# A two-layer graph kernel: one stream of adjacency chunks over four buffers, asked for by SP alone

## The chip, the cores and the metric

One core of one Trainium2 chip. The metric is the device time of one execution in microseconds (us), from the first to the last instruction with the little that lies around them; lower is better. The kernel before takes 2912.93 us, the median of 3 runs (2908.44 to 2913.75). DVE is VectorE, ACT ScalarE, POOL GpSimd, PE TensorE and SP SyncE.

## The reference

`x` is 8192 x 128, `adj` 8192 x 8192 (256 MiB in float32, never symmetric in its values). Two graph layers follow each other, each with a residual and a layer norm:

```python
messages = x @ W_msg + b_msg
gates = sigmoid(messages @ W_q @ (messages @ W_k).T / sqrt(128) + gate_bias) * adj * adj
agg = gates @ messages
upd = relu(concat([x, agg], 1) @ W_upd + b_upd)
x1 = layernorm(x + (layernorm(upd) * gamma + beta))
d = rsqrt(sum(adj + I, 1))
z = ((adj + I) * d[:, None] * d[None, :]) @ x1 @ W1 + b1
out = layernorm(x1 + relu(z))
```

The second layer needs the whole of `x1` times `d` (called y here) before a column of `adj` can be multiplied by it, so parts of `adj` are read twice.

## The kernel before

**Chunks and tiles.** `adj` is read in chunks of 512 rows by 1024 columns (2 MB), each by four DMAs of 512 KB, one for a quarter of the columns, which lands in 32 of the 128 partitions (`load_chunk`, L267). A chunk is cut into four tiles (v = 0 to 3). DVE transposes a tile in blocks into one of the `adjT` buffers, a ring of RING = 8 (`turn`, L924, the transpose at L937).

**Steps.** The work is written out by hand as 512 gate steps, in eight ranges of 64 (a range is 1024 rows of the output), and a tail of 56 steps with work. One gate step turns one tile into gates: PE computes logits (six matmuls, L789), ACT the sigmoid (L618) and the square of the tile (L614), DVE the product (`gate`, L944), PE the aggregate (four matmuls, L804); POOL adds up the degrees (L438, L440). PE asks for the logits of step g + 1 in step g and waits for the product of step g - 1. In this text 3.24 is step 24 of range 3.

**Hops.** A hop tile adds y of one column, times a tile of `adj`, into `hop_ps` (L829 for v = 0 and 2; for v = 1 and 3 the tile is first split in a high half on ACT, L625, and a low half on POOL, L444, and takes six matmuls, L836). Where the column's y exists already, the hop is done with the gate tile itself (a fused hop: range rg has 8 of them per earlier column, at its end). The others are hop-only tiles, whose chunk is read again: `add_range` (L108) gives range rg the 2 rg chunks of column rg - 1, tile by tile, evenly over the steps from HOP_START = 32 to 63. Range 7 keeps 12 of its 14 chunks for the tail, which has 112 hop tiles, two a step. A visit (the four tiles of a chunk) ends with `add_hop` on DVE (L946), from one of the two halves of `hop_ps`.

**The middle stage.** At the start of each range the column just finished goes through update, norms and y over some 22 steps (`MID`, L35); it has SP load 512 KB of transposed x and four pieces of x (`load_cols`, L339). Its staging tiles are views of the hop buffers (`mid_tiles`, L206).

**The order of each queue.** Each engine runs its own list in step order. DVE in step s does the product of s, closes visits, and then turns tiles up to LEAD = 5 ahead of the first tile of step s + 1 (`turn_to`, L1020). A transpose whose chunk has not landed therefore holds up every product behind it.

**Buffers and requests.** Gate chunks have two buffers (`nat_g`), hop-only chunks two others (`nat_h`). When a chunk's last tile has been turned, the next-but-one chunk of the same kind is loaded: SP asks for quarters 0 and 1 (L383 to L387), ACT for quarters 2 and 3, the latter in ACT's own order, behind the square of the chunk's last tile (`next_chunk`, L585). The first two hop chunks of a range are asked for by SP in steps 24 and 28, all four quarters at once (`first0`, `first1`, L399 to L403), since the middle stage holds the buffers until then. ACT also asks for k, m and q (L562, L568, L573): 1.5 MB of k and m every eight steps. In range 0 the buffers `nat_h` hold the prologue's tiles (L201 to L203), and SP stores and loads for the prologue between the chunks (`keep_chunk`, L318; `load_x`, L313).

**The tail and the end.** In the tail, chunks come through the two `nat_h`, and the final stage uses `nat_g`: SP loads x1 (`load_res`, L354) and stores the output (`store_out`, L361), each of which waits first.

```python
def turn_to(limit, step):
    while due[0] < min(limit, len(tiles)) and (due[0] < RING or until[due[0] - RING] <= step):
        turn(tiles[due[0]])
        due[0] += 1
```

Of the kernel before, what the change touches and what calls it, by code (L numbers as in the profile page):

```python
# [56 lines left out]
@dataclass  # L57
class Visit:
# [9 lines left out]
class Plan:  # L68
    def __init__(self):
        self.tiles, self.gates, self.hops, self.splits, self.visits = [], [], [], [], []  # L70
        self.hops_of, self.tiles_of = [], []
        self.chunks = ([], [])
        self.chunk_range = []
# [12 lines left out]
    def tile(self, block, col, v, hop_only, step):  # L86
        stream = self.chunks[hop_only]
        if v == 0:
            stream.append((block, col))
            if hop_only:  # L90
                self.chunk_range.append(min(step // RANGE, NC - 1))
        t = Tile(len(self.tiles), block, col, v, len(stream) - 1, hop_only)
        self.tiles.append(t)
        self.tiles_of[step].append(t)
        return t

# [11 lines left out]
    def add_range(self, rg):  # L108
# [5 lines left out]
        placed = 0  # L114
        for at in range(RANGE):
# [30 lines left out]
def build(nc, x, adj, W_msg, b_msg, W_q, W_k, gate_bias, W_upd, b_upd, ln_gamma, ln_beta, W1, b1, out):  # L146
# [14 lines left out]
    with ctx:  # L161
# [9 lines left out]
        nat_g = [sb(f"nat_g{n}", [P, C, CW // A]) for n in range(2)]  # L171
        nat_h = [sb(f"nat_h{n}", [P, C, CW // A]) for n in range(2)]
# [11 lines left out]
        agg_col = sb("agg_col", [P, CW])  # L184
        ident = sb("ident", [P, P])
# [10 lines left out]
        def part(nat, i):  # L196
            return nat[:, 4 * i:4 * i + 4, :].rearrange("p a b -> p (a b)")

        in_h = [part(nat_h[n // 4], n % 4) for n in range(8)]
        in_g = [part(nat_g[n // 4], n % 4) for n in range(8)]  # L200
# [5 lines left out]
        def mid_tiles(c):  # L206
            return in_g if c == NC - 1 else in_h

        y_rows = agg_col[:, :]
        f_res, f_t, f_o = in_g[0:2], in_g[2:4], in_g[4:6]  # L210
# [7 lines left out]
        g_in, h_in = sems("g_in0", "g_in1"), sems("h_in0", "h_in1")  # L218
# [48 lines left out]
        def load_chunk(eng, hop_only, n, parts=(0, 2, 1, 3)):  # L267
            block_, col = plan.chunks[hop_only][n]
# [283 lines left out]
        def _(act):  # L552
# [141 lines left out]
            for step in range(STEPS):  # L694
# [391 lines left out]
```

## Time and profile before

| | |
|---|---|
| median of 3 runs | 2912.93 us |
| the profiled execution, its own time | 2913.92 us |
| its span, first to last instruction | 2912.0 us |
| PE busy, mean granted clock | 90%, 0.949 |
| DVE, ACT, POOL busy | 59%, 50%, 72% |
| DMA | 588.29 MB, mean 202 GB/s |
| of it on SP's queue (q1), on ACT's (q10) | 288.53 MB, 298.09 MB |
| PE idle before the logits, for the product of DVE | 92.8 us |
| DVE waiting for chunks, gate and hop | 203.2 us, 118.0 us |

A group of the profile names an engine, a line, the operation and what it writes and reads. An idle time is put down to what ended it. The granted clock is a share of the full TensorE clock. DMA busy shares above 1 arise where packets of one DMA engine overlap. By the products of DVE (L944), range 0 ends at 315, range 1 at 568, then 850, 1153, 1487, 1851, 2246 and 2573 us; the rest is the tail.

### The profile page before, as it was taken

The numbers are of one execution on the slowest core, as the hardware profiler recorded it, in microseconds if no ns is written. First come the engines' busy times: TensorE is split into PE (matmuls) and PEld (weight loads), VectorE is DVE, ScalarE is ACT, GpSimd is POOL, SyncE is SP. The second block draws the span as 40 slices with busy tenths as digits, with TensorE's granted clock in tenths as the row PEclk, the third lists the DMA queues.
The fourth block names the chain that finished last, engine by engine and source line by source line (L and its number), as shares of the span: only waits on it lengthen the run. The fifth ranks groups of instructions, "written<-read, shape, count | busy, mean of one in ns | idle before, by whom it ended". The sixth has DMA issues, their size and how long they took to land. (4 is left out here: it accounts for less than half of the span.)

```text
span 2912.0 us, 26379 instructions
## 1 busy us (share of the span) xinstructions
PE 2616.8 (90%) x8326; PEld 1579.8 (54%) x8326; DVE 1714.6 (59%) x1873; ACT 1463.0 (50%) x1668; POOL 2092.8 (72%) x1817
## 2 busy tenths in 40 slices
PE   7889979998999899979998899989999989998664
PEld 4555545654665466546665565645555546654433
DVE  5555757665756665656666465655656545556553
ACT  4555655564556454644456444554444645533333
POOL 4666686786878677867878677787776877776554
PEclk9999989999999999989999999999999999999887
DMA  9888999889978997799989999798998786689993
GB/s 229 216 210 216 235 227 210 192 198 232 233 178 205 242 226 173 183 233 218 204 173 239 207 214 192 180 211 186 220 212 180 178 210 167 137 182 240 214 206 75
DMA packets 494688, 588.29 MB, mean 202 GB/s; under 512 B 18387, under 2 KB 453334, under 8 KB 494550
## 3 DMA queue, kind: packets, MB, share of 16 engines
q1 hardware_dynamic: 269974, 288.53, 45.6%
q10 hardware_dynamic: 224576, 298.09, 43.0%
q8 instruction: 66, 1.08, 0.2%
q14 instruction: 72, 0.59, 0.1%
HBM read 548.54 MB, written 38.01 MB: 201 GB/s over the span
## 5 line engine op out<-in xcount | busy, mean ns | idle before, releaser
L789 PE MATMUL lg<-q_sb,k_sb 128*128 128x512 f32 x3072 | 1011.7, 465 | 95.4 <-DVE sq L944 92.8
L944 DVE TENSOR_TENSOR sq<-lg,sq 128x1024 f32<-128x1024 f32 x512 | 622.2, 1215 | 791.8 <-ACT lg L618 791.3
L618 ACT ACTIVATE lg<-lg,gb_col 128x1024 f32<-128x1024 f32 x512 | 556.7, 1087 | 920.6 <-PE lg L789 895.8
L804 PE MATMUL acc<-sq,m_sb 128*128 128x512 f32 x2048 | 994.9, 609 | 0.0
L444 POOL TENSOR_TENSOR adj_lo<-adjT,adj_hi 128x1024 fp32r<-128x1024 f32 x256 | 605.7, 2376 | 388.4 <-ACT adj_hi L625 388.1
L789 PEld LDWEIGHTS lg<-q_sb,k_sb 128*128 128x128 f32 x3072 | 590.5, 193 | 450.2 <-issue 224.8
L937 DVE STREAM_TRANSPOSE adjT<-nat_g 128x1024 f32<-128x1024 f32 x512 | 627.2, 1229 | 211.1 <-DMA nat_g<-in_adj 203.2
L438 POOL TENSOR_TENSOR degp<-degp,adjT 128x512 f32<-128x512 f32 x496 | 636.1, 1283 | 96.2 <-DVE adjT L937 53.9
L440 POOL TENSOR_TENSOR degp<-degp,adjT 128x512 f32<-128x512 f32 x496 | 635.4, 1281 | 38.9
L804 PEld LDWEIGHTS acc<-sq,m_sb 128*128 128x128 f32 x2048 | 400.0, 197 | 366.8 <-issue 333.8
L614 ACT ACTIVATE sq<-adjT 128x1024 f32<-128x1024 f32 x512 | 538.2, 1051 | 18.7 <-issue 8.4
L829 PE MATMUL hop_ps<-adjT,y_f 128*128 128x512 f32 x1024 | 497.7, 615 | 50.3 <-DVE sT L956 32.4
L836 PE MATMUL hop_ps<-adj_hi,y_s 128*128 128x512 f32 x1024 | 383.6, 423 | 35.1 <-POOL adj_lo L444 35.1
L937 DVE STREAM_TRANSPOSE adjT<-nat_h 128x1024 f32<-128x1024 f32 x288 | 345.1, 1218 | 118.0 <-DMA nat_h<-in_adj 118.0
L625 ACT ACTIVATE adj_hi<-adjT 128x1024 fp32r<-128x1024 f32 x256 | 265.2, 1050 | 285.8 <-PE hop_ps L836 211.4
L829 PEld LDWEIGHTS hop_ps<-adjT,y_f 128*128 128x128 f32 x1024 | 198.9, 197 | 219.6 <-issue 162.1
L836 PEld LDWEIGHTS hop_ps<-adj_hi,y_s 128*128 128x128 f32 x1024 | 194.5, 190 | 112.2 <-POOL adj_lo L444 58.8
L836 PE MATMUL hop_ps<-adj_lo,y_s 128*128 128x512 f32 x512 | 201.7, 394 | 0.0
L836 PEld LDWEIGHTS hop_ps<-adj_lo,y_s 128*128 128x128 f32 x512 | 97.5, 190 | 32.4 <-issue 13.8
L956 DVE TENSOR_TENSOR sT<-hop_ps,sT 128x512 f32<-128x512 f32 x114 | 77.4, 679 | 18.2 <-PE hop_ps L836 16.2
L640 ACT ACTIVATE nat_g<-nat_g,nmr,rstd 128x128 f32<-128x128 f32 x72 | 28.8, 480 | 109.6 <-POOL nmr L490 109.6
L424 POOL TENSOR_TENSOR nat_h<-nat_h 128x1024 fp32r<-128x1024 f32 x7 | 16.7, 2379 | 81.4 <-ACT nat_h L601 81.4
(98 smaller groups left out, 722.8 us busy)
## 6 DMA issues: line engine op xcount, KB each, us to landing
nat_g<-in_adj SPq DMA_DIRECT2D x260, 512.0 KB, 8.4
nat_g<-in_adj ACTq DMA_DIRECT2D x252, 512.0 KB, 6.8
nat_h<-in_adj SPq DMA_DIRECT2D x172, 512.0 KB, 9.9
nat_h<-in_adj ACTq DMA_DIRECT2D x116, 512.0 KB, 9.6
k_sb<-k_split ACTq DMA_DIRECT2D x56, 1024.0 KB, 10.2
m_sb<-messages ACTq DMA_DIRECT2D x56, 512.0 KB, 9.4
y_s<-y_split SPq DMA_DIRECT2D x21, 512.0 KB, 12.6
k_split<-k_sb SPq DMA_DIRECT2D x8, 1024.0 KB, 5.4
```

The source lines that it names most:

```text
L438: nc.gpsimd.tensor_tensor(to, to, first, ALU.add).then_inc(deg_done, 1)
L440: nc.gpsimd.tensor_tensor(to, to, second, ALU.add).then_inc(deg_done, 1)
L444: nc.gpsimd.tensor_tensor(adj_lo[t.split % SPLIT][:, :], adjT[t.n % RING][:, :], adj_hi[t.split % SPLIT][:, :].bitcast(F32), ALU.subtract) ...
L614: nc.scalar.activation(sq[g % SQR][:, :], adjT[t.n % RING][:, :], ACT.Square).then_inc(squared, 1)
L618: nc.scalar.activation(lg[g % 2][:, :], lg[g % 2][:, :], ACT.Sigmoid, bias=gb_col[:, :], scale=float(D) ** -0.5).then_inc(probs, 1)
L625: nc.scalar.activation(adj_hi[t.split % SPLIT][:, :], adjT[t.n % RING][:, :], ACT.Copy).then_inc(hi_done, 1)
L789: last = nc.tensor.matmul(lg[g % 2][:, bank(slot)], k_sb[j % 2][:, kp, tile_at(2 * t.v + slot)], q_sb[:, qp, bank(h)], start=(kp == 0 and ...
L804: last = nc.tensor.matmul(acc[:, bank(h)], m_sb[j % 2][:, tile_at(2 * t.v + slot)], sq[g % SQR][:, bank(slot)], start=(at in (0, V) and sl ...
L829: last = nc.tensor.matmul(to, y_f[n][:, tile_at(t.v + slot)], adjT[t.n % RING][:, bank(slot)], start=(t.v == 0 and slot == 0), stop=False)
L836: last = nc.tensor.matmul(to, y_s[n][:, yp, tile_at(t.v - 1 + slot)], half[:, bank(slot)], start=False, stop=(t.v == V - 1 and slot == 1 a ...
L937: nc.vector.transpose(adjT[t.n % RING][:, :].rearrange("p (k c s) -> p k c s", k=2, s=BLK), nat[t.chunk % 2][:, :, 2 * t.v * BLK:(2 * t.v ...
L944: nc.vector.tensor_tensor(sq[g % SQR][:, :], lg[g % 2][:, :], sq[g % SQR][:, :], ALU.mult).then_inc(gated, 1)
```

## The change

All chunks, gate and hop-only, form one stream in the order of their first tiles, and chunk n uses buffer n mod 4 of four buffers `nat` (in range 0 only two of them, n mod 2, since the other two hold the prologue's tiles). A chunk is loaded when the last tile of the chunk that had its buffer before (`then`) has been turned; SP asks for all four quarters, ACT for none. The middle stage and the final stage get tiles of their own (`rows_sb`, `res_sb`; `m_sb` and `sq` in the final stage), so `first0` and `first1` go. RING is 6, LEAD 3, and hop-only tiles are spread over steps 24 to 63. The rule for the half of `hop_ps` that a hop-only visit uses now goes by the step in which the visit ends.

```diff
-RING = 8
+RING = 6
 SPLIT = 2
 SQR = 4
-LEAD = 5
-HOP_START = 32
+LEAD = 3
+HOP_START = 24
 KEPT_BACK = 12
 SPLIT_V = (1, 3)
+NAT = 4
+EARLY = 2 * NC
...
-           yhi=18, ylo=18, keep=19, yt=20, yadd=21, first0=24, first1=28)
+           yhi=18, ylo=18, keep=19, yt=20, yadd=21)
...
+    def add_chunk(self, block, col):
+        n = len(self.chunks)
+        buf = n % 2 if n < EARLY else n % NAT
+        older = [m for m, ch in enumerate(self.chunks) if ch.buf == buf]
+        if older:
+            assert self.tiles[self.chunks[older[-1]].last].v == V - 1
+            self.chunks[older[-1]].then = n
+        self.chunks.append(Chunk(block, col, buf, len(older), len(self.tiles)))
...
+        turned_over = V * 2 * (NC - rg)
+        due = [max(0, at + 1 - HOP_START) * len(units) // (RANGE - HOP_START) for at in range(RANGE)]
...
-            upto = len(units) * max(0, at + 1 - HOP_START) // (RANGE - HOP_START)
-            for b, c, w in units[placed:upto]:
-                self.hop(self.tile(b, c, w, True, step), step, 1 if rg + q // 2 >= NC else b % 2)
-            placed = upto
+            for n in range(placed, due[at]):
+                b, c, w = units[n]
+                ends = next(i for i in range(RANGE) if due[i] > n + V - 1 - w)
+                self.hop(self.tile(b, c, w, True, step), step, 1 if ends >= turned_over else b % 2)
+            placed = due[at]
...
-        nat_g = [sb(f"nat_g{n}", [P, C, CW // A]) for n in range(2)]
-        nat_h = [sb(f"nat_h{n}", [P, C, CW // A]) for n in range(2)]
+        nat = [sb(f"nat{n}", [P, C, CW // A]) for n in range(NAT)]
...
+        rows_sb, res_sb = sb("rows_sb", [P, CW]), sb("res_sb", [P, CW])
...
-        f_res, f_t, f_o = in_g[0:2], in_g[2:4], in_g[4:6]
+        f_res, f_t, f_o = ([t[:, :] for t in three] for three in (m_sb, sq[0:2], sq[2:4]))
...
-        def load_chunk(eng, hop_only, n, parts=(0, 2, 1, 3)):
-            block_, col = plan.chunks[hop_only][n]
-            nat, came = (nat_h if hop_only else nat_g)[n % 2], (h_in if hop_only else g_in)[n % 2]
+        def load_chunk(eng, n, parts):
+            ch = plan.chunks[n]
             for a in parts:
-                src = adj[block_ * RB:(block_ + 1) * RB, col * CW + a * (CW // A):col * CW + (a + 1) * (CW // A)]
-                eng.dma_start(nat[a * BLK:(a + 1) * BLK, :, :],
-                              src.rearrange("(c s) w -> s c w", s=BLK)).then_inc(came, DMA)
+                src = adj[ch.block * RB:(ch.block + 1) * RB, ch.col * CW + a * (CW // A):ch.col * CW + (a + 1) * (CW // A)]
+                eng.dma_start(nat[ch.buf][a * BLK:(a + 1) * BLK, :, :],
+                              src.rearrange("(c s) w -> s c w", s=BLK)).then_inc(nat_in[ch.buf], DMA)
...
-                t = mid_tiles(c)
-                if c < NC - 1:
-                    sp.wait_ge(turned, max([v.n for v in tiles if v.hop_only and v.chunk == last_hop_chunk[c]], default=-1) + 1)
-                    sp.wait_ge(klo_rd, NC)
-                    sp.wait_ge(q_kept, DMA * 2 * (NC - 1))
+                if c == 0:
                     sp.wait_ge(xT_kept[0], DMA * NC // 2)
                     sp.wait_ge(xT_kept[1], DMA * NC // 2)
-                else:
-                    sp.wait_ge(turned, gates[-1].n + 1)
-                sp.dma_start(t[0], xT_dram[:, col_at(c)]).then_inc(cols_in, DMA)
+                sp.wait_ge(x1_kept, DMA * c)
+                sp.wait_ge(y_rd, 2 * c)
+                sp.dma_start(rows_sb[:, :], xT_dram[:, col_at(c)]).then_inc(cols_in, DMA)
...
-                    if t.v == V - 1 and t.chunk + 2 < len(plan.chunks[t.hop_only]):
-                        if not t.hop_only or plan.chunk_range[t.chunk + 2] == plan.chunk_range[t.chunk]:
-                            sp.wait_ge(turned, t.n + 1)
-                            load_chunk(sp, t.hop_only, t.chunk + 2, (0, 1))
+                    if t.v == V - 1 and (n := plan.chunks[t.chunk].then) >= 0:
+                        sp.wait_ge(turned, t.n + 1)
+                        load_chunk(sp, n, (0, 2, 1, 3))
+                if step == RANGE - 1:
+                    sp.wait_ge(klo_rd, NC)
+                    sp.wait_ge(q_kept, DMA * 2 * (NC - 1))
+                    for p in range(2):
+                        sp.wait_ge(xT_kept[p], DMA * NC // 2)
+                    load_chunk(sp, EARLY + 2, (0, 2, 1, 3))
+                    load_chunk(sp, EARLY + 3, (0, 2, 1, 3))
...
-                for n in range(2):
-                    if (c := at_mid(f"first{n}", step)) is not None and c < NC - 1:
-                        sp.wait_ge(x1_kept, DMA * (c + 1))
-                        sp.wait_ge(y_rd, 2 * (c + 1))
-                        load_chunk(sp, True, [i for i, r in enumerate(plan.chunk_range) if r == c + 1][n])
...
-            def next_chunk(t):
-                n = t.chunk + 2
-                if t.v == V - 1 and n < len(plan.chunks[t.hop_only]):
-                    if not t.hop_only or plan.chunk_range[n] == plan.chunk_range[t.chunk]:
-                        act.wait_ge(turned, t.n + 1)
-                        load_chunk(act, t.hop_only, n, (2, 3))
...
-                    next_chunk(gates[step + 1])
...
-                        if t.hop_only:
-                            next_chunk(t)
...
-                nat, came = (nat_h, h_in) if t.hop_only else (nat_g, g_in)
+                ch = plan.chunks[t.chunk]
                 if t.v == 0:
-                    dve.wait_ge(came[t.chunk % 2], A * DMA * (t.chunk // 2 + 1))
+                    dve.wait_ge(nat_in[ch.buf], A * DMA * (ch.use + 1))
```

## Rows read from the trace of the kernel before

**Rows 1.** The page, part 1: busy time, share of the span, instructions.

```profile
PE 2616.8 (90%) x8326; PEld 1579.8 (54%) x8326; DVE 1714.6 (59%) x1873; ACT 1463.0 (50%) x1668; POOL 2092.8 (72%) x1817
```

**Rows 2.** Timeline of PE, range 1, gate steps alone: start us, us, instructions, idle before.

```profile
403.57 1.95 PE L789 MATMUL lg<-q_sb,k_sb 128*128 128x512 f32 x6
...
406.68 1.96 PE L789 MATMUL lg<-q_sb,k_sb 128*128 128x512 f32 x6
...
416.26 2.93 PE L789 MATMUL lg<-q_sb,k_sb 128*128 128x512 f32 x6 [5.92 <-DVE sq L944]
```

**Rows 3.** Stages, steps 32-63, ranges 4-6: PE, PEld, DVE, ACT, POOL busy; PEclk, DMA, GB/s.

```profile
1295.00:1487.00 192.00, 192.00 (x621) 116.74 (x620) 120.07 (x110) 96.58 (x97) 151.89 (x93) 1.00 1.02 202
1629.00:1851.00 222.00, 214.94 (x681) 129.70 (x680) 129.16 (x120) 102.17 (x102) 164.13 (x100) 0.98 0.92 195
2007.00:2246.00 239.00, 227.51 (x724) 137.02 (x723) 138.91 (x130) 106.89 (x106) 173.95 (x104) 0.99 0.91 200
```

**Rows 4.** The same table, steps 20 to 31 of ranges 1 to 7.

```profile
392.00:448.00 56.00, 42.76 (x125) 25.29 (x125) 29.05 (x26) 24.48 (x24) 44.62 (x36) 0.85 1.07 242
650.00:706.00 56.00, 43.31 (x131) 26.14 (x130) 29.73 (x26) 24.73 (x24) 41.50 (x33) 0.88 1.06 243
931.00:986.00 55.00, 42.94 (x129) 25.73 (x128) 29.71 (x27) 24.62 (x24) 39.60 (x32) 0.88 1.08 244
1237.00:1295.00 58.00, 42.90 (x127) 25.59 (x126) 28.89 (x25) 24.73 (x24) 35.86 (x29) 0.85 1.08 245
1571.00:1629.00 58.00, 50.06 (x155) 29.51 (x153) 30.00 (x27) 28.40 (x28) 42.27 (x31) 0.94 1.06 243
1935.00:2007.00 72.00, 63.58 (x190) 37.12 (x189) 31.89 (x30) 30.39 (x30) 48.20 (x34) 0.91 0.83 191
2341.00:2414.00 73.00, 61.08 (x191) 36.32 (x190) 32.03 (x30) 30.39 (x30) 46.74 (x33) 0.93 0.86 196
```

**Rows 5.** DMA issues, steps 20-31 of range 1: count, KB each, median landing.

```profile
nat_h<-in_adj SPq DMA_DIRECT2D x7, 512.0 KB, 18.4
```

**Rows 6.** Timeline of VectorE at step 24 of range 1.

```profile
413.86 1.25 DVE L937 STREAM_TRANSPOSE adjT<-nat_g 128x1024 f32<-128x1024 f32 x1 [8.98 <-DMA nat_g<-in_adj]
```

**Rows 7.** VectorE's waits, steps 20-31, ranges 6 and 7: us total, times, longest.

```profile
DVE adjT L937 <- DMA nat_g<-in_adj: 8.6, 2, 8.2
...
DVE adjT L937 <- DMA nat_g<-in_adj: 11.7, 3, 11.3
```

**Rows 8.** Chunk loads at the start, SP alone: first, last issue; us to landing.

```profile
L272 SPq DMA_DIRECT2D nat_g<-in_adj x4: 332/485/488, 6.6 to 8.0; - x4
...
DMA to landing us min/median/max: 4.3/7.1/9.9
...
L272 SPq DMA_DIRECT2D nat_g<-in_adj x4: 857/2304/3884, 9.2 to 17.8; - x4
...
DMA to landing us min/median/max: 11.2/11.5/13.0
```

**Rows 9.** The tail, 2574 to 2862: turns and waits for nat_h; DMA issues.

```profile
L937 DVE STREAM_TRANSPOSE adjT<-nat_h x106: 1200/1222/1247, 2573.2 to 2858.9; 128x1024 f32<-128x1024 f32 x106
...
  DMA nat_h<-in_adj: 115.4, 27
...
out<-nat_g SPq DMA_DIRECT2D x20, 128.0 KB, 2.8
```

**Rows 10.** The waits of SP's own queue: us in total, times, longest.

```profile
SPq L365 <- ACT nat_g L640: 86.6, 8, 18.3
```

**Rows 11.** The page, part 5: the two halves of a split; busy, mean ns, idle before.

```profile
L444 POOL TENSOR_TENSOR adj_lo<-adjT,adj_hi 128x1024 fp32r<-128x1024 f32 x256 | 605.7, 2376 | 388.4 <-ACT adj_hi L625 388.1
...
L625 ACT ACTIVATE adj_hi<-adjT 128x1024 fp32r<-128x1024 f32 x256 | 265.2, 1050 | 285.8 <-PE hop_ps L836 211.4
```

**Rows 12.** PE's waits, 59 to 315 (range 0): us in total, times, longest.

```profile
PE hop_ps L750 <- DMA nat_h<-in_x: 29.8, 6, 7.1
```

**Rows 13.** One chunk asked for by SP and ACT at 2642.5 to 2642.9: us to landing.

```profile
DMA to landing us min/median/max: 5.2/7.5/9.1
```

More of the change, by code:

```diff
@@ L57 @@
 @dataclass
+class Chunk:
+    block: int
+    col: int
+    buf: int
+    use: int
+    first: int
+    last: int = -1
+    then: int = -1
+@dataclass
 class Visit:
@@ L71, in __init__ @@
         self.hops_of, self.tiles_of = [], []
-        self.chunks = ([], [])
-        self.chunk_range = []
+        self.chunks = []
         self.kept = []
@@ L86, in tile @@
     def tile(self, block, col, v, hop_only, step):
-        stream = self.chunks[hop_only]
         if v == 0:
[L89 to L92, printed above, removed]
+            self.add_chunk(block, col)
+        chunk = next(n for n in reversed(range(len(self.chunks))) if (self.chunks[n].block, self.chunks[n].col) == (block, col))
+        t = Tile(len(self.tiles), block, col, v, chunk, hop_only)
+        self.chunks[chunk].last = t.n
         self.tiles.append(t)
@@ L194, in build, with part @@
         mv = sb("mv", [P, KT, 2])
[L196 to L200, printed above, removed]
+        def part(whole, i):
+            return whole[:, 4 * i:4 * i + 4, :].rearrange("p a b -> p (a b)")
+        in_h = [part(nat[2 + n // 4], n % 4) for n in range(8)]
         p_x, p_xT, p_mT = in_h[0:2], in_h[2:4], in_h[4]
@@ L217, in build @@
             "const_in", "made", "vec_ps", "vec_done", "wt_ps", "wt_rd", "wg_ps", "wg_rd")
-        g_in, h_in = sems("g_in0", "g_in1"), sems("h_in0", "h_in1")
+        nat_in = sems(*(f"nat_in{n}" for n in range(NAT)))
         k_in, m_in, q_in = sems("k_in0", "k_in1"), sems("m_in0", "m_in1"), sems("q_in0", "q_in1")
@@ L306, in last_use @@
             return max(t.hop for t in gates[rg * RANGE:(rg + 1) * RANGE] if t.col == c)
-        last_hop_chunk = [max(i for i, r in enumerate(plan.chunk_range) if r == rg) if rg in plan.chunk_range else -1
-                          for rg in range(NC)]
         @block.sync
@@ L448, in add_beta @@
                 pool.wait_ge(xres_in, A * DMA * (c + 1))
-                res = by_slot(mid_tiles(c)[2])
+                res = by_slot(res_sb[:, :])
                 nc.gpsimd.tensor_tensor(res, res, vec_all[:, 1:2, :].to_broadcast([P, KT, D]), ALU.add).then_inc(beta_rd, 1)
             def gamma(c):
-                rows = mid_tiles(c)[3]
+                rows = rows_sb[:, :]
                 pool.wait_ge(n_rd, 2 * (c + 1))
@@ L458, in affine @@
             def affine(c):
-                rows, res = mid_tiles(c)[3], mid_tiles(c)[2]
+                rows, res = rows_sb[:, :], res_sb[:, :]
                 pool.wait_ge(gam_rd, c + 1)
@@ L577, in keep_x1 @@
                 act.wait_ge(x1_rd, 2 * (c + 1))
-                act.dma_start(x1_dram[c], mid_tiles(c)[4]).then_inc(x1_kept, DMA)
+                act.dma_start(x1_dram[c], res_sb[:, :]).then_inc(x1_kept, DMA)
             def keep_y(c):
@@ L635, in relu @@
                 act.wait_ge(upd_ps, c + 1)
-                nc.scalar.activation(mid_tiles(c)[1], mid_ps(c)[:, :], ACT.Relu, bias=bu_col[:, :]).then_inc(relu_rd, 1)
+                nc.scalar.activation(rows_sb[:, :], mid_ps(c)[:, :], ACT.Relu, bias=bu_col[:, :]).then_inc(relu_rd, 1)
             def normalise(dst, src, tiles_=range(KT)):
@@ L655, in scale_y @@
                 for k in HALVES[part]:
-                    last = nc.scalar.activation(y_rows[:, tile_at(k)], mid_tiles(c)[4][:, tile_at(k)], ACT.Copy,
+                    last = nc.scalar.activation(y_rows[:, tile_at(k)], res_sb[:, tile_at(k)], ACT.Copy,
                                                 scale=dinv[:, c * KT + k:c * KT + k + 1])
@@ L937, in turn @@
                 nc.vector.transpose(adjT[t.n % RING][:, :].rearrange("p (k c s) -> p k c s", k=2, s=BLK),
-                                    nat[t.chunk % 2][:, :, 2 * t.v * BLK:(2 * t.v + 2) * BLK]
+                                    nat[ch.buf][:, :, 2 * t.v * BLK:(2 * t.v + 2) * BLK]
                                     .rearrange("p c (k r) -> p k c r", k=2)).then_inc(turned, 1)
```

18 lines of the change are left out of this document (8 added, 10 removed).

## The prediction

> **What bounds the kernel now.** I read the page first, then tables by stage, then the timelines of PE and DVE where a stage lost time, then DMAs. PE is busy 90% of the span [rows 1], so PE's work is the floor and the question is where the other tenth lies. A step with no hop starts its logits 3.11 us after the last one [rows 2]. In range 4, steps 32 to 63 take 192 us with PE busy throughout at full clock [rows 3]: less 32 x 3.11 = 99.5, that leaves 92.5 us for 64 hop tiles, 1.45 us each. So the second halves of the ranges are PE-bound already, apart from 7 and 11 us of idle time in ranges 5 and 6 [rows 3].
>
> The loss stands in steps 20 to 31 [rows 4]. Twelve steps need 37.3 us, plus 1.45 for each fused hop (8 in range 5, 12 in ranges 6 and 7), but take 55 to 73. There the granted clock is 0.85 to 0.94 instead of 1.0, and in ranges 1 to 5 the DMAs are full at 243 to 245 GB/s. The reader is to see one cause: SP asks for a range's first two hop chunks in steps 24 and 28, all eight pieces on top of the gate chunks, and a piece of them needs 18.4 us [rows 5]. The next gate chunk lands late, DVE sits 8.98 us before a transpose [rows 6], and the product queued behind that transpose leaves PE idle for 5.92 us; PE's first logits then take 2.93 us instead of 1.95, since the clock fell [rows 2]. So such a wait costs about its whole length: 5.9 idle and 1 to 2 of slow matmuls.
>
> **Part 1, the pile-up of steps 20 to 31 goes.** Hop chunks no longer come in a lump, and a chunk is mostly asked for three chunks ahead instead of one. What can go in ranges 1 to 4 is the stage less its need: 18.7 + 18.7 + 17.7 + 20.7 = 75.8 [rows 2, 4]. Range 5: 58 - 37.3 - 11.6 = 9.1. In ranges 6 and 7 the rest over the need is 17 to 18, but DVE's waits for chunks are only 8.6 and 11.7 [rows 7], and I count those. Sum: 105 gained; at most 121 if ranges 6 and 7 lose all they have over, at least 85 if each range keeps 3 for unevenness.
>
> **Part 2, new waits where a hop chunk parks in the stream.** Four buffers in turn are four only if chunks end in the order in which they begin. With 8 hop-only tiles over 40 steps (ranges 1 and 7) a hop chunk's tiles are five steps apart: in range 1 steps 28, 33, 38, 43. The chunk that takes its buffer is the gate chunk of step 44: one tile later. The same happens at the end (last tile in step 63, next owner first used in the next range's step 0). Four such swaps: 1.44, 2.0, 7.44 and the tail's first chunk. By the plan, every swap from range 3 on but range 7's has eight tiles or more between.
>
> The price: on SP alone, four pieces issued from 6.6 to 8.0 land 4.3 to 9.9 us after issue, the last at 17.9, so a chunk takes 11.3 us and pieces come (17.9 - 10.9) / 3 = 2.3 us apart; the next chunk's last piece, issued at 17.8, lands at 29.0 [rows 8]. And it is not alone: the gate tile of step 43 stands ahead of the hop tile in SP's list, so SP first asks for that tile's successor chunk, needed later, and the urgent one follows: 11.3 + 4 x 2.3 = 20.5 us from the first request. With LEAD 3 that request comes two steps before DVE needs the tile: at 1.44 two steps and one hop are 7.7, wait 13; at the other three the steps carry a fused hop, 10.5, wait 10. With 2 us for two swaps in range 2 that have four tiles between: 45 lost. Low end: no chunk ahead and 4 us of cover, 4 x 7 = 30; high end: k and m too (1.5 MB, three pieces, 7 us more each), 73.
>
> **Part 3, the dense halves.** Range 5 gets exactly two tiles a step instead of one to three, so two visits no longer meet: I take its 7 us of idle time [rows 3]; range 6 still has three-tile steps and keeps its 11. Ends: 0 and 18. Hop work that moves to steps 24 to 31 is the same PE work and costs nothing by itself.
>
> **Part 4, the tail.** It is bound by chunks: 27 waits of 115.4 us in all, and turns run from 2573.2 to 2858.9 [rows 9], 286 us from the last gate. After the change 26 chunks are still to come when the stream turns to it (its first is one of the swaps above). On SP alone: 26 x 9.2 = 239; SP's x1 loads (8) and output stores (20 of 128 KB [rows 9], as 5 pieces) add 13 x 2.3 = 30; with 2 of latency 271. The stream starts two steps (9 us) and the swap's wait (10) before the last gate: 252 against 286, 34 gained. I take off 6 because SP now waits for outputs ahead of all four quarters; its longest such wait, 18.3 us [rows 10], is less than the 28 us that three loaded chunks last. 28 gained. Ends: 0 (SP's waits do stop the stream) and 77 (the rival on queues).
>
> **Part 5, LEAD 3 and RING 6.** RING less LEAD stays 3, so a turn waits for the same old tile. The lead matters for a split tile: transpose 1.2, high half 1.05, low half 2.4 [rows 9, 11], 4.7 us before its hop. Two tiles a step at LEAD 3 still leave one whole step (6.0 us) or more. Cost nothing; the cover is that step, and the rival below prices its absence.
>
> **Part 6, the rest.** Range 0 keeps two buffers. PE there waits 29.8 us for x [rows 12], whose load is asked for behind prologue stores and now also behind all of a chunk's quarters, but those are asked for earlier than ACT did: zero, within 15 either way. The staging tiles cost nothing: the same loads in the same steps, and SP's wait there is for y of the column before, long done. ACT loses its chunk issues, and gains nothing where PE is full [rows 3].
>
> **Sum**, against the profiled execution of 2913.9: - 105 + 45 - 7 - 28 = 2818.9; the median lies 1.0 lower: **2818 us**.
>
> **One queue or two.** The same four pieces asked for by SP and ACT together landed 9.1 us after the last of the issues at 2642.5 to 2642.9 [rows 13]: 9.5 us against 11.3, or 1.9 us a piece against 2.3. So I count SP alone as the slower.
>
> The Trainium skill (DMA: Bandwidth & Descriptors, "Issuing engines are not separate DMA queues") says that DMAs started by several engines interleave on the same 16 DMA engines and that several issuers save issue time only. The two landings do not agree with it here [rows 8, 13]; by that rule the time would be that of the first rival.
>
> **Rivals.**
> - SP alone moves pieces every 1.9 us. Swaps: 9.5 + 7.5 = 17.0 instead of 20.5, 14 less in all. Tail: 26 x 7.5 + 13 x 1.9 + 2 - 19 = 203, still above the 162 that 112 hop tiles need, 49 more gained. 2818 - 14 - 49 = **2755**. For: two chunk loads at once fill the DMAs beyond what one queue shows [rows 4]. Against: [rows 8]. 7%.
> - The four buffers don't act as four: other swaps wait too, behind k, m and the piled requests, and the tail gains nothing. 85 gained, 73 lost: **2902**; a little worse and it is level. For: the DMAs stay near full. Against: eight tiles are 20 us of PE work. 11%, of which 4 level, 2 slower.
> - Slower: the shorter lead starves PE. Its place is the 168 steps of ranges 1 to 7 with two tiles or more; DVE waits for the sigmoid, then turns, and ACT's high half, POOL's low half and PE follow with nothing in hand. At 1 us a step it costs 168: **2986**; it decides from 0.56 us a step (94 / 168). Against: the 6.0 us of cover above, and PE without any gap in range 4 [rows 3]. 7%.
> - Slower: pieces on SP's one queue come every 3 us when ACT's k and m share the engines. Tail 26 x 12 + 39 + 2 - 19 = 334, 48 lost instead of 28 gained; swaps 73; part 1 half gone: 2914 - 52 + 73 + 48 = **2983**. 4%.
>
> **How the numbers follow.** The forecast has 71%, and its own bounds run from 2913 - 121 + 30 - 18 - 40 = 2764 to 2914 - 85 + 73 = 2902, seldom at all ends at once. I give 2765 to 2890, which holds most of it and the better part of the second rival. A measurement here tells 0.2% (6 us) from no change. Faster by more: 71 + 7 + 5 = 83%; within: 4%; slower: 7 + 4 + 2 = 13%.
>
> **What would show it.** Right: DVE's waits for chunks in steps 24 and 28 gone; new waits of about 10 us for the chunks of 1.44, 2.0, 7.44 and the tail's first; second halves still at clock 1.0; the tail's turns within some 260 us of the last gate. Wrong: PE waiting for POOL's low half in the dense steps, landings on SP more than 2.3 us apart with a backlog, or waits spread over many swaps.

## The result: 44 us gained of the 95 forecast

The kernel before took 2910.68 us beside it (median of 4 runs, 2906.44 to 2913.75), the changed one 2866.99 (4 runs, 2863.06 to 2869.16): ratio 0.9849, 95% interval [0.9831, 0.9868], 43.7 us. The sign and the range held; the size did not. The profiled execution took 2866.45 us with a span of 2864.6, against 2913.92 and 2912.0.

The first thing to read is a table by part, from the end of one gate product to the end of another. It says at once where the forecast failed.

| part | before | after | change | forecast |
|---|---|---|---|---|
| range 0 | 314.6 | 340.3 | +25.7 | 0 |
| ranges 1 to 7, steps 0 to 19 | 588.6 | 612.1 | +23.5 | 0 |
| ranges 1 to 7, steps 20 to 63 | 1670.2 | 1606.3 | -63.9 | -67 (-105 + 45 - 7) |
| tail, to the end of the span | 338.8 | 305.9 | -32.9 | -28 |
| the span (parts are rounded) | 2912.0 | 2864.6 | -47.4 | -95 |

What was worked out from rows came out near its sums, though in the third row by errors that cancel: with the swaps mended (tiles in consecutive steps, below) those steps gain 126 us where 112 were forecast, and the swaps cost 62 where 45 were. What was priced at nothing cost 49 us. The page of the changed kernel, PE's busy time, SP's and ACT's queues, and the transposes of tiles and of x (busy us, mean ns, idle before and its releaser):

```profile
PE 2594.2 (91%) x8326; PEld 1567.9 (55%) x8326; DVE 1716.4 (60%) x1873; ACT 1463.2 (51%) x1668; POOL 2100.0 (73%) x1817
...
q1 hardware_dynamic: 464278, 481.49, 79.1%
q10 hardware_dynamic: 30272, 105.13, 11.7%
...
L939 DVE STREAM_TRANSPOSE adjT<-nat 128x1024 f32<-128x1024 f32 x800 | 961.1, 1224 | 133.8 <-DMA nat<-in_adj 133.5
...
L752 PE MATMUL hop_ps<-ident,nat 128*128 128x128 f32 x128 | 23.1, 340 | 55.4 <-DMA nat<-in_x 54.2
```

PE is busy for 23 us less than in [rows 1], 193 MB have moved from ACT's queue to SP's, DVE waits 133.5 us for chunks in the whole run, and PE 54.2 for x.

**The pile-up is gone.** Stages of the changed kernel (columns: PE, PEld, DVE, ACT and POOL busy with counts, granted clock, DMA share, GB/s), steps 20 to 31 of ranges 1, 4, 5 and 6:

```profile
438.00:477.00 39.00, 39.00 (x130) 23.54 (x129) 30.27 (x27) 24.50 (x25) 36.04 (x30) 1.00 1.01 238
...
1278.00:1323.00 45.00, 45.00 (x150) 27.32 (x149) 35.46 (x32) 27.55 (x27) 38.73 (x29) 1.00 0.98 229
1591.00:1647.00 56.00, 56.00 (x186) 34.11 (x185) 38.05 (x34) 32.52 (x32) 50.00 (x34) 1.00 0.99 233
1933.00:2006.00 73.00, 68.95 (x223) 41.75 (x222) 40.50 (x37) 34.27 (x34) 55.70 (x37) 0.98 0.71 165
```

These answer to [rows 4]: up to range 5 PE fills the stage and the clock is 1.0 where it was 0.85 to 0.94, though the stage now holds hop tiles as well. Steps 32 to 63 of ranges 1, 5, 6 and 7:

```profile
477.00:629.00 152.00, 127.34 (x406) 77.39 (x406) 84.20 (x74) 74.94 (x75) 99.58 (x71) 0.93 0.89 204
...
1647.00:1845.00 198.00, 198.00 (x642) 120.56 (x641) 122.31 (x113) 97.40 (x98) 156.94 (x97) 1.00 0.96 213
2006.00:2218.00 212.00, 212.00 (x687) 129.28 (x686) 130.25 (x122) 100.56 (x100) 165.65 (x100) 1.00 1.02 219
2379.00:2559.00 180.00, 165.42 (x530) 100.14 (x529) 88.36 (x81) 84.41 (x84) 130.04 (x85) 0.97 0.70 157
```

Ranges 5 and 6 are full [rows 3]; ranges 1 and 7 are not, with PE idle for 25 and 15 us. There lie the swaps.

**Range 0: x comes right behind a chunk's pieces.** SP's own list in the changed kernel (start us, us, line, transfer, count), then PE's next work:

```profile
88.69 3.00 SPq L290 DMA_DIRECT2D nat<-in_adj  x4
91.74 0.49 SPq L335 DMA_DIRECT2D x_transposed<-nat  x1
...
94.97 0.88 SPq L330 DMA_DIRECT2D nat<-in_x  x1
```

```profile
100.34 1.95 PE L791 MATMUL lg<-q_sb,k_sb 128*128 128x512 f32 x6
110.67 1.97 PE L752 MATMUL hop_ps<-ident,nat 128*128 128x128 f32 x8 [8.39 <-DMA nat<-in_x]
```

The load of x is asked for last, behind four chunk pieces and five stores. These land one after another in the order of their issues, from 94.0 to 108.5 us; x, asked for at 94.97, lands at 110.63, and PE waits.

PE's waits for x are 54.2 us against 29.8 [rows 12], 24.4 more, beside the 25.7 that range 0 lost; DVE waits for no chunk there.

**In step 1.5 PE waits 18 us.** SP and PE again:

```profile
349.86 8.59 SPq L290 DMA_DIRECT2D nat<-in_adj  x3
358.61 2.17 SPq L360 DMA_DIRECT2D rows_sb<-x_transposed  x1
```

```profile
373.23 2.04 PE L860 MATMUL hop_ps<-rows_sb,w_ut 128*128 128x512 f32 x2 [18.05 <-DMA rows_sb<-x_transposed]
```

The column of transposed x for the first middle stage stands behind the pieces of several chunks, two of which are asked for at once as range 0 ends: SP needs from 334.3 to 358.4 us to issue those eight pieces, and the column lands 14.4 us after its own issue.

**The swaps.** DVE and PE at step 1.43, and SP's issues of the two chunks asked for just before:

```profile
513.49 1.23 DVE L946 TENSOR_TENSOR sq<-lg,sq 128x1024 f32<-128x1024 f32 x1 [0.73 <-ACT lg L623]
533.20 1.25 DVE L939 STREAM_TRANSPOSE adjT<-nat 128x1024 f32<-128x1024 f32 x1 [18.49 <-DMA nat<-in_adj]
```

```profile
535.61 2.93 PE L791 MATMUL lg<-q_sb,k_sb 128*128 128x512 f32 x6 [14.06 <-DVE sq L946]
```

```profile
L290 SPq DMA_DIRECT2D nat<-in_adj x8: 312/540/3155, 509.7 to 518.7; - x8
...
  DVE adjT L939: 18.5, 1
...
DMA to landing us min/median/max: 5.6/13.0/15.4
```

All of DVE's waits for chunks in ranges 1 to 7 (us in all, times, longest):

```profile
DVE adjT L939 <- DMA nat<-in_adj: 84.0, 7, 19.5
```

They stand where the plan put them: 18.5 and 19.5 us turning ahead for 1.44 and 2.0, 14.8 and 15.0 for 7.44 and the tail's first chunk, 7.3 and 7.6 in range 2, and one of 1.3.

### The profile page after: what moved, and what is told of

It reads as the page before. It is cut to its first block and busy times, and to the rows that moved or that the text cites. A ratio compares the mean times of both kernels' runs of the same rounds, so it can differ in the third digit from the quotient of the medians.

```text
span 2864.6 us, 26367 instructions
## 1 busy us (share of the span) xinstructions
PE 2594.2 (91%) x8326; PEld 1567.9 (55%) x8326; DVE 1716.4 (60%) x1873; ACT 1463.2 (51%) x1668; POOL 2100.0 (73%) x1817
## 5 line engine op out<-in xcount | busy, mean ns | idle before, releaser
L939 DVE STREAM_TRANSPOSE adjT<-nat 128x1024 f32<-128x1024 f32 x800 | 961.1, 1224 | 133.8 <-DMA nat<-in_adj 133.5
L456 POOL TENSOR_TENSOR adj_lo<-adjT,adj_hi 128x1024 fp32r<-128x1024 f32 x256 | 611.9, 2398 | 334.5 <-ACT adj_hi L630 334.2
L831 PE MATMUL hop_ps<-adjT,y_f 128*128 128x512 f32 x1024 | 488.6, 608 | 23.4 <-issue 13.8
L436 POOL TENSOR_TENSOR nat<-nat 128x1024 fp32r<-128x1024 f32 x7 | 16.6, 2379 | 112.4 <-ACT nat L606 112.4
L447 POOL TENSOR_TENSOR degp<-adjT 128x512 f32<-128x512 f32 x16 | 20.4, 1272 | 75.8 <-PE hop_ps L850 75.7
L752 PE MATMUL hop_ps<-ident,nat 128*128 128x128 f32 x128 | 23.1, 340 | 55.4 <-DMA nat<-in_x 54.2
## 6 DMA issues: line engine op xcount, KB each, us to landing
y_s<-y_split SPq DMA_DIRECT2D x21, 512.0 KB, 12.4
y_f<-y_whole SPq DMA_DIRECT2D x21, 256.0 KB, 11.9
```

The lines of the kernel that those rows point to most:

```text
L456: nc.gpsimd.tensor_tensor(adj_lo[t.split % SPLIT][:, :], adjT[t.n % RING][:, :], adj_hi[t.split % SPLIT][:, :].bitcast(F32), ALU.subtract) ...
L831: last = nc.tensor.matmul(to, y_f[n][:, tile_at(t.v + slot)], adjT[t.n % RING][:, bank(slot)], start=(t.v == 0 and slot == 0), stop=False)
L939: nc.vector.transpose(adjT[t.n % RING][:, :].rearrange("p (k c s) -> p k c s", k=2, s=BLK), nat[ch.buf][:, :, 2 * t.v * BLK:(2 * t.v + 2) ...
```

## The experiments

Each is one run with its profile, beside the kernel before on the same chip (2914.39 us for the first four, 2915.84 for the next four, 2908.64 for the last two); the last was timed in five rounds. Runs of one kernel differ by 6 to 13 us (the four of the changed one, the nine of the kernel before on the last chip), so gains of that size are read from the parts of the traces. The first two edit the kernel before and do one part of the change alone.

### The lead alone

```diff
-LEAD = 5
+LEAD = 3
```

> The kernel before with LEAD 3 instead of 5 and nothing else. Two theories of why range 0 grew from 315 to 340 us. Theory late request: with LEAD 3 DVE turns a chunk's last tile two steps later, so its successor's pieces, and the prologue's stores and the load of x that stand behind them in SP's list, start some 6 us later in each group of eight steps: range 0 ends at 333 to 341 us here, and PE's waits for x grow from 30 to over 45 us. Theory one queue: x is late because SP's queue now holds four pieces ahead of it instead of two: then range 0 stays at 315 plus or minus 5. Ranges 1 to 7: either theory gives the waits of steps 24 and 28 within 3 us of the kernel before; the total is 2930 to 2940 (late request) or 2905 to 2918 (one queue).

Measured 2846.19 us: 68 less than before, where neither theory had it faster by more than 10. Range 0 takes 11 us more, ranges 1 to 7 take 50 less and the tail 29 less. What the lead changes is how late a queue comes to a request. SP and ACT run their lists in step order, and the further ahead a chunk's last tile is turned, the longer its buffer lies free before they reach the load. For gate chunks it is ACT that comes late, since it asks for the second half behind the square of the chunk's last tile: from the end of that transpose to ACT's issues in ranges 1 to 7 it is 9.9 us in the kernel before and 2.8 here (medians of 220 each), while SP's issues follow after 0.4 in both. In the tail it is both queues. In the kernel before, DVE's turns, of which the last frees a buffer at 2744.7, then the requests of ACT and SP for that buffer:

```profile
2741.19 3.49 DVE L937 STREAM_TRANSPOSE adjT<-nat_h 128x1024 f32<-128x1024 f32 x3
```

```profile
2748.09 0.86 ACTq L272 DMA_DIRECT2D nat_h<-in_adj  x2
```

```profile
2755.56 0.34 SPq L359 DMA_DIRECT2D nat_g<-x_layer  x1
2755.95 0.96 SPq L272 DMA_DIRECT2D nat_h<-in_adj  x2
```

With the lead of three, one buffer's requests:

```profile
2752.93 0.84 SPq L272 DMA_DIRECT2D nat_h<-in_adj  x2
...
2752.94 0.91 ACTq L272 DMA_DIRECT2D nat_h<-in_adj  x2
```

ACT asked 3.4 us late and SP 11.3, behind the load of x1 that stands ahead in its list and waits for the final stage. In the last ten chunks of the tail SP was 5.8 to 12.4 us late; with the lead of three both queues ask within 0.1 us of the turn, for all 26 chunks. DVE's waits for chunks in the tail, 115.4 us in 27 [rows 9], fell to

```profile
DVE adjT L937 <- DMA nat_h<-in_adj: 27.3, 16, 4.1
```

In range 0 the smaller lead cost something, as PE's wait for x rose:

```profile
PE hop_ps L750 <- DMA nat_h<-in_x: 44.3, 6, 8.2
```

### SP alone, nothing else

```diff
-load_chunk(sp, t.hop_only, t.chunk + 2, (0, 1))
+load_chunk(sp, t.hop_only, t.chunk + 2)
...
-                    next_chunk(gates[step + 1])
...
-                        if t.hop_only:
-                            next_chunk(t)
```

> The kernel before with SP asking for all four quarters of every chunk, ACT for none; LEAD 5, RING 8, two buffers of each kind as they were. Theory one queue: range 0 ends at 333 to 341 us. Theory late request: range 0 ends at 300 to 316, since ACT's late halves go. The tail separates the price of one queue with two buffers: pieces 2.3 us apart make a chunk at least 11.3 us with no overlap of request and landing, so 27 chunks take 290 to 310 us instead of 286 if SP alone is slower; 270 to 285 if ACT's late requests cost more than one queue. Steps 20 to 31 stay within 5 us each of the kernel before, as the pile-up stays. Total 2880 to 2910 (late request), 2930 to 2950 (one queue).

Measured 2835.42 us, 79 less than before: more than the whole change gains. Range 0 fell by 33 us to 281, below both forecasts, ranges 1 to 7 by 57, with 7 to 12 gained in steps 20 to 31 of each, where at most 5 were expected. For range 0 SP's list shows why. With a lead of five the chunk ahead of x was asked for long before it (its last piece at 73.47), and the next chunk's pieces come only behind x.

```profile
87.32 1.26 SPq L315 DMA_DIRECT2D nat_h<-in_x  x1
88.79 17.16 SPq L272 DMA_DIRECT2D nat_g<-in_adj  x8
```

PE's wait for x:

```profile
PE hop_ps L747 <- DMA nat_h<-in_x: 9.0, 6, 1.7
```

So the one queue alone does not make range 0 longer. The order of SP's list is the same in both kernels and in both experiments (a chunk's pieces, five stores, x); what differs is how long before x the last piece is asked for. It is 14.9 us in the kernel before, 6.0 with the lead alone, 13.8 here and 4.5 in the changed kernel, and x lands 11.6, 14.8, 8.7 and 16.2 us after its request (medians of six loads). In the kernel before ACT's pieces come 1.6 us before x on the other queue, and DVE waits 43.6 us for chunks in range 0 as well; here the former are gone and 8.6 of the latter are left, so not all of the 33 us need be x. The tail grew by 12 to 350 us, with 128 us of waits for chunks: two buffers on one queue are too few there.

### x ahead of the stores

The changed kernel with the load of x moved to an earlier step of SP's list:

```diff
                     keep_chunk(c)
-                    if c + 1 < NC:
-                        load_x(c + 1)
...
+                if step % (2 * V) == V and step < 2 * V * (NC - 2):
+                    load_x(step // (2 * V) + 2)
```

> The changed kernel with one move in SP's list: the load of the x rows of column c + 1 stands ahead of the pieces of the chunk before it and of the prologue's stores, six steps earlier. If range 0 is bound by x standing behind pieces and stores, PE's waits for x (54 us) fall under 10, and range 0 falls from 340 to 285 to 300 us, under the 315 of the kernel before; total 2815 to 2830. If range 0 is bound by the DMAs' total (62 MB), the wait moves to chunks and range 0 stays over 325; total 2850 to 2867.

Measured 2809.75 us, 57 less than the changed kernel and a little below the range given. The load that was asked for at 94.97 is asked for at 67.34, ahead of the next chunk's pieces and of the stores. Range 0 takes 280 us, PE no longer waits for x at all, and from step 8 to 31 the clock is 1.0 where it had been 0.85 and 0.88. The late request for x was the whole loss of range 0, which is now 35 us shorter than before the change too. The five other experiments on the changed kernel that leave x where it was have range 0 at 338 to 342 us.

### The column ahead of the chunks

```diff
+                    load_cols(0)
                     load_chunk(sp, EARLY + 2, (0, 2, 1, 3))
                     load_chunk(sp, EARLY + 3, (0, 2, 1, 3))
...
-                if (c := at_mid("cols", step)) is not None:
+                if (c := at_mid("cols", step)) is not None and c > 0:
                     load_cols(c)
```

> The changed kernel with the load of the middle stage's x columns of column 0 moved in SP's list ahead of the pieces of chunks 18 and 19, which are the first users of the two buffers that the prologue held. If the 18.1 us that PE waits in step 1.5 is only that order, the step falls from 27.4 to under 6 us and the total by 20 to 24, to 2843 to 2847. If the load is late because the DMAs are full there, PE still waits over 8 us and the total falls by less than 12.

Measured 2843.89 us, 23 less. The first eight steps of range 1 are back from 52.4 to 31.5 us, and PE's gap there is gone.

### Two streams, the rest as changed

The kernel before with the lead of three, SP's four quarters (both as above) and x ahead of the stores.

> The kernel before with three edits: lead of three, SP asks for all four quarters, x asked for ahead of the stores. So it is e3_x_early (2809.8 us) with two streams of two buffers instead of one stream of four, and with the hop work still from step 32. Theory (the one stream trades gains in ranges 5 and 6 and in the tail against the swaps' waits in ranges 1 and 7, and these nearly cancel): range 0 about 280, ranges 5 and 6 some 25 us each and the tail some 40 us longer than in e3, ranges 1 and 7 some 35 and 25 us shorter, steps 20 to 31 at 41 to 46 us; in all 2795 to 2825. Rival (the four buffers are what removes the pile-up of steps 20 to 31): those stages are back at 54 us and more, 2840 or above.

Measured 2832.40 us, 23 more than the same with one stream (2809.75) and a little over the range given. By parts against that run: ranges 1 and 7 are 35 and 27 us shorter, the tail 25 longer, ranges 3 to 6 10, 16, 16 and 13 longer. So the stream (with its hop work from step 24) gains in the middle ranges and the tail, and its swaps, with the late column of step 1.5 (20 us of range 1's 35), give most of that back. DVE's waits for chunks in ranges 1 to 4 of this run:

```profile
DVE adjT L934 <- DMA nat_g<-in_adj: 64.9, 9, 10.8
```

They stand in steps 30 and 35 mostly, behind the lump of a range's first two hop chunks, which this kernel still has; the kernel before had 108.7 there, in 24. So the rival holds in part: requests in good time shorten the pile-up and move it some steps on, and only the one stream removes it. The cleanest sign is a stage without a hop-only tile in either kernel, steps 20 to 31 of range 1. The first line is this run, the second the changed kernel with hop work from step 32 (below):

```profile
358.00:404.00 46.00, 38.90 (x129) 23.76 (x128) 29.54 (x26) 24.75 (x25) 37.63 (x31) 0.92 1.07 251
```

```profile
436.00:473.00 37.00, 37.00 (x125) 22.52 (x124) 29.19 (x26) 24.51 (x25) 34.26 (x28) 1.00 1.05 248
```

The DMAs carry about as much in both (251 and 248 GB/s); the one stream takes the 37 us that the prediction gives as the need, with the clock at 1.0.

### A hop chunk's tiles in consecutive steps

```diff
+        if V * len(todo) <= RANGE - HOP_START:
+            starts = [HOP_START + i * (RANGE - HOP_START) // len(todo) for i in range(len(todo))]
+            due = [sum(min(V, max(0, at + 1 - a)) for a in starts) for at in range(RANGE)]
```

> The changed kernel, but in the ranges with few hop chunks (1 to 3) and 7 the four tiles of a hop chunk stand in consecutive steps, so a chunk holds its buffer for four steps and not for sixteen or more. Theory (the waits of 14.8 to 19.5 us at 1.43, 1.63, 7.43 and 7.63 come from the parked chunk, whose successor can only be asked for a tile ahead of its use): these waits go, range 1's second half falls from 151 to about 127 us and range 7's from 180 to about 162, the tail's first wait of 15 goes; 2866 - 24 - 18 - 12 = 2812, 2800 to 2830. Rival (SP's one queue is backed up in these ranges anyway, and the parking only decides which chunk shows it): waits of the same sum turn up at other chunks, 2850 to 2868.

The edit changes the steps of ranges 1 to 4 and 7. Measured 2790.92 us, 76 less than the changed kernel and below the range given. All that is left of DVE's waits for chunks in ranges 1 to 7:

```profile
DVE adjT L942 <- DMA nat<-in_adj: 4.0, 3, 2.8
```

Steps 20 to 63 of ranges 1 to 7 fall from 1606 to 1544 us: the swaps cost 62 there, and they come from the parked chunk, not from a queue that is full anyway.

### The urgent chunk first

```diff
-                for t in plan.tiles_of[step]:
+                for t in sorted(plan.tiles_of[step], key=lambda t: plan.chunks[t.chunk].then):
```

> The changed kernel, but of the chunks that SP asks for in one step the one needed first is asked for first. At 1.43 and the three like it the urgent chunk then has no other chunk's four pieces in front of it: at 2.3 us a piece it lands 9.2 us sooner. Theory (a third to a half of each of the waits of 14.8 to 19.5 us is the place in the queue, the rest the late request): the waits fall to 6 to 10 us, 2830 to 2842. Rival (the queue is backed up, and the chunk that was put second is now the late one): 2858 to 2868. If the whole wait is the place in the queue: 2805 to 2815.

Measured 2849.83 us, 17 less where 25 to 37 were expected. Of the waits for chunks in ranges 1 to 7, 84.0 us became:

```profile
DVE adjT L939 <- DMA nat<-in_adj: 37.5, 6, 11.9
```

and one more, for 2.0, that the profile puts down to POOL, though the chunk's last piece lands at 607.01, the moment at which the turn starts:

```profile
607.03 1.25 DVE L939 STREAM_TRANSPOSE adjT<-nat 128x1024 f32<-128x1024 f32 x1 [7.99 <-POOL degp L452]
```

The wait at 1.43 fell from 18.5 to 11.9, that for 2.0 from 19.5 to 8.0, those of range 7 from 14.8 and 15.0 to 9.7 and 7.9: the place in the queue was a third to three fifths of them. The saving is smaller, since other loads changed places too: at step 4.5 PE now waits for a column:

```profile
1201.65 2.04 PE L860 MATMUL hop_ps<-rows_sb,w_ut 128*128 128x512 f32 x2 [7.38 <-DMA rows_sb<-x_transposed]
```

### The tail on two queues

```diff
-                        load_chunk(sp, n, (0, 2, 1, 3))
+                        load_chunk(sp, n, (0, 2, 1, 3) if step < plan.tail else (0, 1))
...
                             high(t)
+                        if step + 1 >= plan.tail and t.v == V - 1 and (n := plan.chunks[t.chunk].then) >= 0:
+                            act.wait_ge(turned, t.n + 1)
+                            load_chunk(act, n, (2, 3))
```

> The changed kernel, but in the tail ACT asks for two of the four quarters of each chunk, as the kernel before did. Theory (SP's queue alone carries 205 to 222 GB/s there and DVE waits 2 to 5 us for nearly every chunk of its second half, but ACT's high half, POOL's low half and PE are nearly as slow: in the kernel before with lead 3 DVE waits for almost no chunk and still turns 36 tiles in 100 us): pieces come 1.9 us apart or faster, DVE's waits for chunks mostly go, the tail gains 5 to 20 us; 2846 to 2861. Rival 1 (one queue is the tail's bound): 26 chunks by 1.6 us, 40 us gained, 2820 to 2832. Rival 2 (the engine that asks makes no difference to the transfer): no change, 2862 to 2870, and pieces still 2.3 us apart.

Measured 2864.31 us, a gain of 3 where 5 to 20 were expected. DVE's waits for chunks in the tail, 49.5 us in 13 in the changed kernel, are gone to the last, and the tail is only 3 us shorter, which the total alone could not tell from nothing. In a chain of waits over 2610 to 2650, the first line says what holds it instead:

```profile
by line: POOL adj_lo L456 41.2%; PE hop_ps L841 12.7%; issue 9.7%; PE hop_ps L834 8.4%; DVE adjT L942 6.2%; POOL rows_sb L474 5.9%; POOL rows_sb L467 5.8%; ACT adj_hi L630 5.4%; POOL sd L495 1.6%; POOL rstd L497 1.6%; POOL sd L494 1.6%; POO
```

POOL holds it there, with the low halves and the norms of the last column. Over the whole tail POOL's low halves are 21% of that chain, and much of the rest is the final stage's steps on DVE, ACT and POOL, each under 8%. So the tail as changed is not bound by its chunks.

### Hop work from step 32

```diff
-HOP_START = 24
+HOP_START = 32
```

> The changed kernel with hop-only work from step 32 on, as before, instead of step 24; all else as changed. Theory (the dense halves of ranges 5 and 6 grew shorter because no step, or half as many, has three hop tiles; with work from step 32 there are again 8 such steps in range 5 and 16 in range 6): steps 20 to 63 of range 5 take 271 us instead of 255 and those of range 6 301 instead of 285, as with two streams in e5_two_streams_rest_same; range 4, which keeps two tiles a step, stays within 5; in all 2885 to 2910. Rival (four buffers in turn, not the spacing, made them shorter): both stay within 4 us, 2860 to 2875.

Measured 2881.21 us, 14 more than the changed kernel, a little under the range. Steps 32 to 63 of ranges 5 and 6 in this kernel:

```profile
1621.00:1843.00 222.00, 214.93 (x681) 129.51 (x680) 129.40 (x120) 100.84 (x100) 164.34 (x100) 0.98 0.93 201
...
1992.00:2232.00 240.00, 228.51 (x723) 137.31 (x722) 139.24 (x130) 104.41 (x104) 173.88 (x104) 0.98 0.95 207
```

That is [rows 3] again, with four buffers in place. Steps 20 to 63 are 15 us longer in range 5 and 19 in range 6 than with the work from step 24: the spacing of the hop tiles made those ranges shorter. It came to less in all, since that part is 5 and 8 us shorter in ranges 1 and 2.

### All four mendings at once

> The changed kernel with the edits of e3_x_early, e4_cols_first, e6_hop_tiles_together and e8_tail_two_queues at once. Theory (they mend four separate places: range 0 by 58 us, step 1.5 by 20, the swaps by 75, the tail by 2 to 5): 2700 to 2725, that is 0.925 to 0.935 of the kernel before. Rival (each loaded the same queue, and what goes at one place turns up at the next): over 2740.

The edits of four experiments above (x ahead of the stores, the column ahead of the chunks, tiles in consecutive steps, the tail on two queues). Measured 2712.96 us (5 runs, 2708.44 to 2714.06) against 2908.64 before (9 runs): ratio 0.9316, interval [0.9297, 0.9335]. The four savings sum to 57 + 23 + 76 + 3 = 159 and 154 came: they add up. PE is at 94%, and the page's line for the transposes is nearly without waits:

```profile
PE 2561.2 (94%) x8326; PEld 1549.1 (57%) x8326; DVE 1729.9 (64%) x1873; ACT 1465.0 (54%) x1668; POOL 2091.6 (77%) x1817
...
L946 DVE STREAM_TRANSPOSE adjT<-nat 128x1024 f32<-128x1024 f32 x800 | 959.8, 1224 | 5.4 <-DMA nat<-in_adj 4.3
```

## Why the prediction was wrong

**The step that failed is Part 6.** It said of range 0 "zero, within 15 either way" and of the staging tiles that they "cost nothing: the same loads in the same steps". Range 0 lost 25.7 us and step 1.5 lost 20 (first eight steps of range 1: 32.1 to 52.4). The reason is one and the same. A step of SP's list is no time: the loads land in the order of the list (94.0 to 110.6 above), and what a load waits for is what was asked for shortly ahead of it. The change put two more quarters of every chunk into that list, and the lead of three has the chunk ahead of x asked for later. Part 6 counted that the pieces "are asked for earlier than ACT did". Against x that is 3 us for ACT's half (4.5 us before x instead of 1.6), but SP's own half comes 10 us later (14.9 before). The runs settle it: PE's wait for x is 29.8 us in the kernel before, 44.3 with the lead alone, 54.2 with the change, 9.0 with SP alone and the old lead, and nothing where x is asked for a chunk earlier. Each of the six waits grew from 5.0 to 9.0 us, as x landed 16.2 us after its request instead of 11.6.

**Part 1: the size held, the cause only in part.** Steps 20 to 63 of ranges 1 to 4 took 847.6 us before and 821.4 after, 780.1 with the swaps taken out of the changed kernel: 67.5 gained there, where 75.8 were forecast. With hop work from step 32, steps 20 to 31 alone gain 74. The one cause named was the lump of eight pieces. It is shown in so far as two streams that keep the lump take 45 to 47 us for steps 20 to 31 of those ranges with every request early, and one stream 37 to 38. But either of the two edits alone brings steps 20 to 63 to 819 (the lead) and 818 (SP alone), with the lump in place; both make ACT's late second halves early or do away with them, which points to these as a second cause. The prediction saw a gate chunk land late and did not ask when its last quarter had been requested. Why two streams with both edits do worse there (839) than with either is open, and with it how much each cause weighs; that run's x and its hop chunks meet the queue at other times, and no run parted them.

**Part 2: the places right, the price too low.** All four swaps and the two in range 2 came where the plan said. At 1.43 the first of the eight pieces was issued at 509.7 and the urgent chunk landed at 533.2: 23.5 us against the 20.5 worked out. The cover was smaller too: DVE was ready 5.0 us after that first issue, not 7.7. So 18.5 came instead of 13; the four sum to 67.8 where 43 were forecast, 82.7 with range 2's two where 45 were. The high end given was 73.

**Part 3: the right place, too small.** Steps 20 to 63 gained 25.6 us in range 5 and 25.0 in range 6, where Parts 1 and 3 gave 16 and 9. Steps with three hop tiles cost more than their idle time, and range 6 has half as many of them now. Measured by undoing it: 15 and 19 us.

**Part 4: right in size by luck, wrong in cause.** 33 gained, 28 forecast. But before, the tail was held up by late requests, SP's as well as ACT's, not by too few buffers: the lead alone gained 29, with the same two buffers on two queues. [rows 10] had SP's part of it. And ridding the changed kernel of every chunk wait gained 3. What the four buffers do in the tail is pay for the single queue: with two buffers on it, and the lead of three, it takes 329 us against 303 with four.

**Part 5: right in the dense steps alone.** Ranges 5 and 6 have PE busy without a gap in steps 32 to 63. But "Cost nothing" was said of the lead in the whole kernel, from split tiles only: by itself it costs 11 us in range 0, and it gains 79 elsewhere, which no part counted.

**The rivals.** The faster one, pieces every 1.9 us on SP alone, did not come: the tail's rate below gives 2.4, and so not the 3 us of the last rival either. Nor did the shorter lead starve PE, nor were there waits over 2 us at swaps other than those named (the longest is 1.3, in range 3). The rival that was missing is a load that comes to stand close behind the moved pieces in SP's list. Its rows lay open: SP's own list in range 0.

## What to carry to other kernels

When loads move to one queue, list for each other load on that queue what stands ahead of it, and how long before it that was asked for, before and after, and price it by the landing of those pieces; "the same step" says nothing. Where a load lands late, look first when its last part was asked for: a request that sits in an engine's list comes late by all that the engine does or waits for ahead of it, and moving the request may do more than adding buffers (79 us for that edit alone here, 44 for the whole change). A buffer in a ring is worth only what its slowest tenant lets it be: keep a tenant's uses together before adding buffers.

## What had not been expected of the hardware

**A queue of chunk pieces has a ceiling that two queues together do not have.** In the tail, 2580 to 2680, the stretch of chunk pieces, first the changed kernel, SP alone (GB/s in 40 slices, then the transfers and their median landing):

```profile
GB/s 218 195 235 225 220 226 224 223 225 218 223 222 221 220 222 220 220 221 220 221 221 221 221 224 223 331 249 219 217 217 220 219 218 220 217 218 217 220 216 220
...
nat<-in_adj SPq DMA_DIRECT2D x44, 512.0 KB, 13.0
```

and with the tail on two queues:

```profile
GB/s 310 36 197 319 313 113 349 299 216 334 276 108 0 253 298 292 311 281 239 300 278 265 5 9 308 284 344 335 347 306 253 242 327 299 320 343 242 326 307 263
...
nat<-in_adj SPq DMA_DIRECT2D x24, 512.0 KB, 7.9
nat<-in_adj ACTq DMA_DIRECT2D x24, 512.0 KB, 8.7
```

SP alone stays flat at about 220 GB/s, with a backlog; 0.524 MB at that rate is 2.4 us a piece. SP and ACT together pass 300 in many slices and then run dry, since the work asks for no more. It is not a ceiling of the queue as such: in steps 8 to 19 of range 0, where stores and loads of other shapes go between the pieces, SP's queue carried 273 GB/s in the run with x ahead of the stores. Here the Trainium skill (DMA: Bandwidth & Descriptors, "Issuing engines are not separate DMA queues") differs from the measurement: by it a second issuing engine saves issue time alone, while these pieces to 32 partitions moved faster, and the measurement decides. It mattered little to the time, since the tail is not bound by its chunks. Why two queues carry more of these pieces than one, no run here shows.

**A short wait on a load costs more than itself.** With x ahead of the stores range 0 fell by 61 us where PE had waited 54.2 for x: the granted clock of steps 8 to 19 rose from 0.85 to 1.0 with the waits gone, and PE's busy time from 59 us to the end of the range fell from 222 to 211 us.
